# The ScalarE copy of the router logits placed after the square of the first tile

**Trace summary.** The page is one execution under the profiler, slowest core; times in us unless marked ns, Lnnn a source line. Parts: engine busy times, 40 slices in busy tenths (PEclk is TensorE's granted clock), DMA queues, the critical chain, the costliest instruction groups (busy, mean ns, idle before and its releaser), DMA issues.

```text
span 2200.7 us, 42645 instructions
## 1 busy us (share of the span) xinstructions
PE 2072.1 (94%) x9352; PEld 1629.3 (74%) x9353; DVE 1337.6 (61%) x3194; ACT 829.4 (38%) x1572; POOL 799.3 (36%) x622
## 2 busy tenths in 40 slices
PE   7999999999988888884999999999999999999997
PEld 5888878888756666553788888887878778888885
DVE  7655554555388778773556565655555555655554
ACT  3444434444466666651222222222222222222222
POOL 4676746676426656642111111111111111111111
PEclk9999999999999989986999999999999999999998
DMA  8766555656646766766855558558775965865544
GB/s 269 249 205 206 170 202 168 206 169 204 202 149 226 243 222 220 233 242 212 240 125 130 124 132 237 129 126 238 190 178 124 286 167 127 233 135 126 128 109 78
DMA packets 294089, 404.89 MB, mean 184 GB/s; under 512 B 50904, under 2 KB 189144, under 8 KB 286176
## 3 DMA queue, kind: packets, MB, share of 16 engines
q1 hardware_dynamic: 166272, 258.79, 37.5%
q0 software_dynamic: 30096, 72.12, 16.1%
q10 hardware_dynamic: 97488, 71.77, 10.3%
HBM read 210.57 MB, written 191.98 MB: 183 GB/s over the span
## 4 chain that ended last, share of the span: by engine, by line
PE 46%; DMA 4%; issue 1%; SPq 1%; ACTq 1%; DVE 0%; ACT 0%; POOL 0%; DVEq 0%; POOLq 0%
PE bank L1864 46%; DMA act_rows<-hact 2%; DMA out_rows<-orow,cur_tok 1%; ACTq L1113 1%; DMA wbuf<-expert_split 0%; SPq L582 0%; DMA arow<-act_rows 0%; DMA expert_rows<-rows,dest 0%; DVE x_t_lo L1710 0%; ACT x_t_hi L1095 0%; DVE orow L1769 0%; DVE act_t_lo L1727 0%; DMA meta<-expert_rows 0%; SPq L580 0%; ACT act_t_hi L1119 0%
## 5 line engine op out<-in xcount | busy, mean ns | idle before, releaser
L1864 PE MATMUL bank<-wbuf,x_t_hi 128*128 x2168 | 685.4, 397 | 30.6 <-DVE x_t_lo L1710 27.5
L810 POOL DMA_INDIRECT out_rows<-orow,cur_tok x135 | 209.0, 1548 | 973.1 <-DVE orow L1769 772.6
L1864 PEld LDWEIGHTS bank<-wbuf,x_t_hi 128*128 128x128 f32 x2168 | 409.7, 189 | 131.0 <-issue 32.4
L1864 PE MATMUL bank<-wbuf,x_t_lo 128*128 x1084 | 430.0, 397 | 0.0
L1864 PE MATMUL bank<-wbuf,act_t_hi 128*128 x1072 | 340.2, 399 | 11.6 <-DVE act_t_lo L1727 7.2
L1716 DVE TENSOR_TENSOR hact<-bank,gact 128x512 f32<-128x512 f32 x135 | 93.3, 691 | 376.3 <-PE bank L1864 362.6
L1864 PEld LDWEIGHTS bank<-wbuf,act_t_hi 128*128 128x128 f32 x1072 | 202.7, 190 | 63.0 <-issue 14.7
L1864 PEld LDWEIGHTS bank<-wbuf,x_t_lo 128*128 128x128 f32 x1084 | 205.2, 189 | 49.7
L1864 PE MATMUL bank<-wbuf,act_t_lo 128*128 x536 | 213.0, 397 | 0.0
L1095 ACT ACTIVATE x_t_hi<-bank 128x512 fp32r<-128x512 f32 x135 | 81.0, 600 | 293.7 <-PE bank L1864 281.6
L1119 ACT ACTIVATE act_t_hi<-bank 128x512 fp32r<-128x512 f32 x132 | 79.1, 599 | 290.6 <-DMA arow<-act_rows 224.9
(11 more groups left out here) (231 smaller groups left out, 3893.8 us busy)
## 6 DMA issues: line engine op xcount, KB each, us to landing
wbuf<-expert_split SPq DMA_DIRECT2D x24, 1536.0 KB
act_rows<-hact ACTq DMA_DIRECT2D x135, 256.0 KB
xrow<-expert_rows SPq DMA_DIRECT2D x538, 64.0 KB
arow<-act_rows ACTq DMA_DIRECT2D x536, 64.0 KB
expert_split<-split_hi SPq DMA_DIRECT2D x32, 768.0 KB, 3.4
expert_split<-split_lo SPq DMA_DIRECT2D x32, 768.0 KB, 5.9
q_rows<-qf SPq DMA_DIRECT2D x16, 1024.0 KB, 6.8
qb<-q_rows SPq DMA_DIRECT2D x16, 1024.0 KB, 7.3
```

What stands on the lines that cost most here:

```text
L810: pool.indirect_dma_start(out=out, out_offset=bass.IndirectOffsetOnAxis(cur_tok[at][:, 0:1], 0), in_=orow[at % 2][:, :], in_offset=None, c ...
L1864: last = mm(dst, stationary(a, f), moving(b, f), start=(first and k == 0), stop=(k == parts * n - 1), skip_group_check=not first)
```

**Starting point.**

- median of three runs: 2201.59 us (2185.91 to 2202.67)
- profiled execution, its own time: 2202.67 us
- its span in the trace: 2200.7 us
- TensorE busy: 2072.1 us (94%)
- VectorE busy: 1337.6 us (61%)
- ScalarE busy: 829.4 us (38%)
- GpSimd busy: 799.3 us (36%)
- mean granted TensorE clock: 0.968 of full speed
- first and last start of the logits copy (L996), 16 of them: 653.2 and 995.3 us
- 808 to 832 us: TensorE, VectorE, ScalarE busy: 20.73, 19.53, 16.57 of 24 us

**Computes.**

```python
x = x + ga * attn(layernorm(x) * (1 + ca) + sa)
h = layernorm(x) * (1 + cb) + sb
var = mean(square(h), -1)
router_input = h * rsqrt(var + 1e-6) * rsqrt(512) * router_scale
logits = router_input @ router_logits          # 512 x 8
probs = softmax(logits); choices = top_2(logits)
weights = probs / sum(probs of the two choices)
x = x + gb * sum over choices k of weights[k] * expert_k(h)
```

**Patch.** In groups 1 to 14 ScalarE's order has `square(g, 0, par)` first and `logits_out(g - 1)` behind it. In the last group, 15, the copy keeps its place ahead of the square. Group 0 has no such copy. No instruction is added or taken away, and no other engine's order is touched.

```diff
             bias_out(g, 3)
-            if before_it:
+            if before_it and not more:
                 logits_out(g - 1)
             square(g, 0, par)
+            if before_it and more:
+                logits_out(g - 1)
             off_squared(g, 2)
             square(g, 1, par)
             if more:
```

**Forecast.** In the second stage TensorE's wait for ScalarE's logits copy was taken as the bound: 8 groups losing 2.55 us each make 20 us, plus 3 us of clock, so 2201.6 + 23 = about 2225 us, 8 times in 10 between 2208 and 2241.

**After the run.** The kernel now needs 0.9% more time.

| | before | with the change |
|---|---|---|
| median of 15 runs | 2193.95 us | 2216.97 us |
| ratio of the runs, 95% interval | | 1.009 [1.0062, 1.0117] |
| span of the profiled run | 2200.7 us | 2217.2 us |
| mean granted TensorE clock | 0.968 | 0.959 |
| TensorE busy | 2072.1 us | 2072.3 us |

The kernel is slower by 0.9%, about 20 us (0.009 x 2193.95). The ratio is taken over the fast runs: two of the changed kernel's fifteen (2230.95 and 2230.99 us) count as slow and are left out of it, as is an execution beside the fifteen that took 3885.73 us at a mean granted clock of 0.537. The first copy starts within 1 us of the same time in both traces, the last one 14.3 us later: the stage from first to last copy took 342.1 us and takes 357.4 us. Ahead of it and behind it the traces agree within 3 us.

The account below looks back on a forecast made before the run.

Parts of the forecast that it names:

- TensorE waits for the copy, and has nothing else in its order: Groups 1 to 14: TensorE already waits 22.7 us for ScalarE's logits copy; a later copy shifts the fourth projection too.
- Eight groups, those whose square waits before the change, lose 2.35 us of wait and 0.6 us of square each, the others nothing: In 8 groups the copy moves back by the square's wait for VectorE's rows plus the square; in 6 nothing moves.
- VectorE absorbs 0.4 us in each of eight groups, 3 us in all: Behind the fourth projection, VectorE takes its tile late; that 0.4 us of slack is subtracted, leaving 2.55 us lost per group.
- The lower clock costs 3 us: Second stage: longer idle stretches may keep TensorE at its lower granted clock for longer, adding 3 us.
- the three terms: Second stage: per affected group 2.35 + 0.6 us lost, 0.4 us absorbed, plus 3 us in all for the lower clock.
- The other side, 0.6 us gained in each of 14 groups: Where logits come late, the early square clears ScalarE for the group's rest, giving 2193 us; faster by over 1%: 0.03.

**Why the prediction was right.**

The main cause of the outcome: ScalarE's copy of the logits, which TensorE waits for, inherited the wait of the square that was put ahead of it. With the order left as it was and only this wait put ahead of the copy, the kernel took 1.0082 times the time before, against 1.009 for the change. How the 20 us divide between the idle time itself and the lower clock behind it stays open.

**TensorE waits for the copy, and has nothing else in its order.** Held. Its idle time ahead of the transposition rose from 18.7 to 46.5 us over 15 copies, and the end of the stage moved by 15.3 us in the trace and by about 20 us in the timed runs. The 22.7 us that the prediction gave as TensorE's wait before the change is that of its weight loads; its matmuls waited 16.6 us in the same stretch, 640 to 960 us.

**Eight groups, those whose square waits before the change, lose 2.35 us of wait and 0.6 us of square each, the others nothing.** Held in size, and in part by luck. Together that is 23.6 us, and the idle time rose by 27.8 us, but not in those groups alone. In the eight it rose by 19.6 us: by 2.3 to 5.0 us in five, and by less than 1 us in three. The other seven copies have 8.2 us, of which two groups have 3.4 and 1.9 us. The sum for one group also left out the copy's own 0.6 us, which used to be done while the square waited: in the group from 813.88 us the rows gave 3.6 us for the copy's move, and TensorE's idle time there rose by 3.5 us. With the change the square came to wait for VectorE in all 14 groups. Which groups lose much depends on whether GpSimd's subtractions fall on VectorE's steps to the normalized rows, and that moves with the timing of the whole stage. Put ahead of the copy without a wait, a square of 0.6 us costs nothing that can be seen: with a spare one there in 14 groups the kernel took 0.9985 [0.9944, 1.0026] of the time before.

**VectorE absorbs 0.4 us in each of eight groups, 3 us in all.** Mis-sized. TensorE's later wait for the mask gave back 18.5 us (21.3 to 2.8). Before the change the mask was late behind the fourth projection: VectorE took the fourth tile late, as it was still choosing experts, and GpSimd's subtractions then held up a short operation ahead of the mask (the rows are from the kernel before):

```profile
820.13 2.54 POOL L772 TENSOR_TENSOR on_lo<-onf,on_hi 128x512 fp32r<-128x512 f32 x2 [3.89 <-ACT on_hi L956]
...
821.42 1.27 DVE L1393 TENSOR_SCALAR rows_mean<-rows_sum 128x2 f32<-128x2 f32 x1
...
822.60 0.18 DVE L1478 TENSOR_TENSOR mkb<-oh 128x32 bf16<-128x32 f32 x1
```

When the projection ends later, both are over: with the change the same short operation takes 0.16 us, and VectorE needs 1.06 us from taking the fourth tile to the mask, where nine groups of fifteen had 2.3 before.

**The lower clock costs 3 us.** Mis-sized the other way. The stretch from the transposition to the end of the fourth projection rose by 16.6 us over 15 groups, while the matmuls ahead of the copy gave back about 9 us, some 7 us on balance. In the group at 827.9 us, behind 5.00 us of idle time, the granted clock was 0.54, where it was 0.64 in the same group before, behind 1.46 us. But 8.7 of the 16.6 us fall in eight groups whose idle time rose by less than 1.6 us, so a longer wait in front is not the whole of it.

In the trace the three terms are 26.5 us of idle time inside the stage, about 7 us of clock and 18.5 us given back, 15.3 us in all, where the prediction had 23.6, 3 and 3.2. The first two were too small and the last was much too small; that the sum of 23 us came near to the 20 us measured (13.6 to 25.7 us by the interval) is partly luck.

**The other side, 0.6 us gained in each of 14 groups.** This did not come: the stage from first to last copy grew from 342.1 to 357.4 us.

The prediction held slower by over 1% likelier (0.55) than within 1% (0.42). The measured 0.9% [0.62%, 1.17%] is just within 1%. The predicted 2225 us counted from the 2201.59 us of three runs; fifteen runs of the kernel before have 2193.95 us, and the changed one 2216.97 us, a difference of 23.0 us between medians. A group takes 22.8 us before the change (342.1 / 15), not the 24 us that the prediction names; nothing in its sum hangs on that.

**What to carry to other kernels.**

In an engine that works in a fixed order, an instruction takes on the waits of whatever stands ahead of it: put the one that releases the busiest engine ahead of one whose inputs come late, and price the swap by that wait, not by the instruction's own time. Count the loss by how late the inputs come, but do not count on the same groups being late once the order has changed, and look one wait further, since slack behind the delay gives part of it back. Ask as well why the inputs are late: here a collision of GpSimd and VectorE was behind it, and with GpSimd's subtractions started later in both kernels the gap between them fell from 20 to about 9 us in the timed runs (the intervals of the two ratios overlap) and from 15.3 to 6.6 us in the traces.

**What the runs showed of the hardware.**

Holding GpSimd's two subtractions back until VectorE had normalized two tiles made the kernel before faster, 0.9934 [0.9904, 0.9965], although it gives GpSimd a later start. The operation that makes the row factors on 2 columns took 1.23 to 1.24 us in 3 of its 32 instances before and never over 0.163 us once GpSimd was held back; one of the normalizing operations on 512 columns took up to 1.78 us before and never over 0.80 us after, by 64 instances in each trace.

Eight added matmuls in each group raised the granted clock of the stage from 0.91 to 0.95 and took 24 us from the stretches that hold the fourth projections, and the timed kernel did not become faster: 1.0018 [0.9983, 1.0053]. TensorE's wait for the mask rose from 21.3 to 25.9 us, and the stretches from rank to the next transposition, in which the added matmuls stand, from 225.7 to 233.7 us.
